# Attention stage on eight cores: the values of a causal head weighed in two bursts instead of four

### Which function is being tuned?

```python
# relative attention ("relative heads")
scores = (einsum('bihd,bjhd->bhij', Q, K) + einsum('bihd,ijd->bhij', Q, rel_k)) * inv_sqrt_dk
attn = softmax(scores)
ctx = einsum('bhij,bjhd->bihd', attn, V) + einsum('bhij,ijd->bihd', attn, rel_v)
...
# causal attention ("causal heads")
att = einsum('bhqd,bhkd->bhqk', q, k) / sqrt(hd)
att = where(tril(ones(T, T)), att, -inf)
y = einsum('bhqk,bhkd->bhqd', softmax(att), v)
```

### Which lines change?

In causal heads the values are now weighed in two bursts: tiles 0 to 2 at tile 4, and tiles 3 to 7 at tile 0 of the next head. Where a burst is due, the whole row of turns stands in front of it; elsewhere nothing of the row moves, except that no burst stands in it any more. Relative heads keep their bursts at even tiles, but head 10 starts with the five tiles of head 9, and head 26 with tiles 6 and 7 of head 25. After the last head's tile 7 five tiles are left instead of two. No instruction is added or taken away, and the order of the turns among themselves stays.

```diff
+    CAUSAL_WEIGHED = {0: 0, 4: 3}
...
     def weighed_after(n, j):
 
-        return n * NS + j if j % 2 == 0 else 0
+        if is_relative(n):
+            return n * NS + j if j % 2 == 0 else 0
+        return n * NS + CAUSAL_WEIGHED.get(j, -NS)
...
                     else:
                         score_keys(n, j)
-                        use_turns(row[0:1])
+                        if due:
+                            use_turns(row)
                         for at in due:
                             weigh_values(at // NS, at % NS)
-                        use_turns(row[1:])
+                        if not due:
+                            use_turns(row)
```

### What does the profiler show before the change?

One profiled execution on the slowest core, in us unless ns is written; L12 is line 12 of the kernel. 1 busy time (PEld: TensorE's weight loads), 2 busy tenths in 40 slices (PEclk: granted clock), 3 DMA queues, 4 the chain that ended last, 5 costly groups with the idle time before them and its releaser, 6 DMA issues. The chain is left out here.

```text
span 623.4 us, 14702 instructions; the slowest of 8 cores (618.3 to 623.4 us)
## 1 busy us (share of the span) xinstructions
PE 583.9 (94%) x5522; PEld 361.9 (58%) x5522; DVE 493.4 (79%) x1508; ACT 435.9 (70%) x728; POOL 252.3 (40%) x259
## 2 busy tenths in 40 slices
PE   4899999999999999999999999979998999889996
PEld 2455555445555555555555555457686787468794
DVE  6367888998888888888887577577789999887563
ACT  3855665548787878887878875647978788576613
POOL 4133447950556766765550002261139634110000
PEclk9999999999999999999999999989999999999999
DMA  6312556300544544445432227820192411000000
GB/s 143 114 31 91 209 194 177 92 21 23 158 147 128 159 135 124 123 126 162 140 123 66 65 77 149 153 72 30 22 325 68 136 34 35 1 2 1 2 1 10
DMA packets 66736, 60.26 MB, mean 97 GB/s; under 512 B 20786, under 2 KB 56393, under 8 KB 66537
## 3 DMA queue, kind: packets, MB, share of 16 engines
q1 hardware_dynamic: 66665, 59.32, 32.5%
HBM read 37.40 MB, written 21.46 MB: 94 GB/s over the span
## 5 line engine op out<-in xcount | busy, mean ns | idle before, releaser
L867 ACT ACTIVATE h_probs<-h_b_ps 128x1024 f32<-128x1024 f32 (+7 forms) x256 | 211.0, 838 | 101.9 <-PE h_b_ps L1094 58.5
L1065 PE MATMUL h_a_ps<-ks,q 96*128 96x512 bf16 (+3 forms) x544 | 158.5, 328 | 1.7 <-DVE h_part_max L914 0.9
L914 DVE TENSOR_REDUCE h_part_max<-h_a_ps 128x1 f32<-128x512 f32 (+4 forms) x320 | 151.5, 501 | 7.9 <-PE h_a_ps L1065 7.9
L894 DVE TENSOR_REDUCE h_part_max<-h_a_ps 128x1 f32<-128x512 f32 (+1 forms) x192 | 101.4, 552 | 41.8 <-PE h_a_ps L1068 20.0
L1163 PE MATMUL h_o_ps<-h_probs,vs 128*32 128x256 f32 (+7 forms) x1280 | 112.4, 311 | 0.3
L1103 PE MATMUL h_b_ps<-q,ks 99*128 99x128 bf16 (+2 forms) x448 | 89.8, 287 | 0.0
L1065 PEld LDWEIGHTS h_a_ps<-ks,q 96*128 96x128 bf16 x544 | 47.6, 97 | 66.4 <-DVE h_part_max L914 30.1
L908 DVE CUSTOM_DVE_ANT_0 h_near<-h_a_ps,rel_rows 128x160 f32<-128x160 f32 (+2 forms) x160 | 48.6, 304 | 17.6 <-PE h_a_ps L1065 17.6
L1658 DVE TENSOR_TENSOR e_mid_pair<-e_mid,e_mid_pair 128x512 fp32r<-128x512 f32 x64 | 55.6, 913 | 6.0 <-ACT e_mid_pair L1543 5.4
L1163 PEld LDWEIGHTS h_o_ps<-h_probs,vs 128*32 128x32 f32 x1280 | 46.4, 109 | 20.3 <-ACT h_probs L867 8.6
L1092 PE MATMUL h_b_ps<-q,ks 99*128 99x512 bf16 (+1 forms) x192 | 52.9, 332 | 4.7 <-DMA q<-h_neg_maxT 3.5
(11 more groups left out here) (347 smaller groups left out, 1056.0 us busy)
## 6 DMA issues: line engine op xcount, KB each, us to landing
rel_rows<-rel SPq DMA_DIRECT2D x16, 768.0 KB, 4.8
window<-h_win SPq DMA_DIRECT2D x16, 768.0 KB, 3.6
rel<-by_distance SPq DMA_DIRECT2D x8, 520.0 KB, 4.0
e_w<-in_exp_w SPq DMA_DIRECT2D x16, 256.0 KB, 4.1
by_distance<-gates SPq DMA_DIRECT2D x8, 512.0 KB, 4.1
by_distance<-window SPq DMA_DIRECT2D x8, 504.0 KB, 5.6
by_distance<-in_mats SPq DMA_DIRECT2D x1, 2647.5 KB, 14.4
split<-h_win SPq DMA_DIRECT2D x3, 768.0 KB, 4.0
```

The lines of the kernel that those rows point to most:

```text
L867: nc.scalar.activation(probs[:, j, lo:S], b_ps[j % 2][:, lo:S], ACT.Exp).then_inc(exp_done, 1)
L894: last = nc.vector.tensor_reduce(parts[:, hf:hf + 1], ps[:, 0:hi - lo], AX.X, ALU.max)
L914: last = nc.vector.tensor_reduce(parts[:, part:part + 1], ps[:, a - lo:b - lo], AX.X, ALU.max)
L1065: last = nc.tensor.matmul(ps[:, a - lo:b - lo], lhs, ks[0:AROWS, u, kind, a:b], start=(m == 0), stop=False, skip_group_check=True)
```

### How fast was the old version?

| what | value |
|---|---|
| median of 3 runs | 628.74 us (627.73 to 631.57) |
| the profiled execution | 625.07 us, span 623.4 us on its slowest core |
| spans of the eight cores | 618.3 to 623.4 us, granted clock 0.994 to 0.997 |
| busy share of the span | PE 94%, DVE 79%, ACT 70%, POOL 40% |

### What was predicted before the run?

The bound turns from TensorE alone into the three banks between it and VectorE. 5.86 + 0.25 + 0.15 = +6.3 us on the profiled 625.07 gives 631.4, plus 3.7 for the runs' median: 635.0 us; range 630.5 to 638.5.

### Did it help?

New time over old: 1.0125, so slower.

Measured together on one chip, four executions each: the changed kernel 636.2 us (634.19 to 640.16), the kernel before 630.15 us (627.73 to 645.59), ratio 1.0125 with a 95% interval of 1.0073 to 1.0177. The forecast was 635.0 from 628.74, a ratio of 1.010. So the change costs time: the interval leaves out 1, and its middle lies just beyond the 1% that the prediction named as the line between a change and none. Some executions of any of these kernels run several per cent longer, whatever the kernel; ratios rest on the undisturbed ones.

The account below looks back on a forecast made before the run.

Parts of the forecast that it names:

- S: Turn of the sums, at tile 2 of a steady head; ready at 3.70 us, held 0.47 us for a bank.
- M: Turn of the maxima, at tile 2 of a steady head; ready at 4.49 us, held 0.36 us for a bank.
- p11: Last of a head's twelve row-score pieces, p0 to p11; TensorE ready at 8.57 us, waits 0.22 us.
- The switches: TensorE's way in and out of a weighing burst; two bursts fewer give 2 x 0.25 = 0.49 us a causal head.
- VectorE ahead of p8: Steady head, before the ninth row-score piece: VectorE idle 1.35 us, where the trace before has 0.70.
- Head 0 to head 2: Head 0 loses its 0.72 us wait as maxima land earlier, -0.82 us; heads 1 and 2 together lose +1.25.
- Heads 10 to 25: Relative heads: head 10 takes head 9's five tiles, +0.2 us; the rest carry the delay along, unpaced by outside transfers.
- Heads 26 to 28: Transfers hide the order's cost; only head 31's load starts later, +0.25 us; without that cover another 2.
- The end of the stage: Of head 29's 0.58 us loss and the longer last burst, between 0.10 and 0.55 us stays; taken as +0.15.
- The first: Rival: VectorE keeps up and only the removed switches count; -4.6 us, 624.1; chance 0.12.
- The second: Rival: late transfer of the maxima on top, +1.6 us at heads 4 to 6 and 29; 636.6; chance 0.18.
- The third: Rival: delay taken back later, at heads 8 and 9 and in the last stage; +4.0 us, 632.7; chance 0.15.

Follow-up runs that it names:

- the merging alone: Changed kernel with its two bursts, but one turn in front of a burst and the rest behind: 635.3 us, ratio 1.006, pitch 8.97.
- the short maxima: Changed kernel with VectorE's maxima of two causal pieces over 128 of 512 columns: 632.96 us in one execution, pitch 8.41.
- The order alone: Kernel before with its four bursts, but the whole row of turns in front of each: 636.89 us, ratio 1.0107, pitch 9.09.
- the last kernel: Kernel before with three bursts and sums at tile 3 only in heads 3-7 and 26-29, loads begun earlier throughout: 625.24 us, ratio 0.9944.
- the early loads: Changed kernel with SyncE's loads waiting for the last head's key scores, not its weighing: 633.55 us, ratio 1.0075.

### Why the prediction came out right, and where it was off

**Holds and pitch.** Predicted: S held 0.47, M 0.36, p11 0.22, p1 0.19, pitch 9.07. Measured by the same steps: 0.57, 0.37, 0.21 and 0.17, pitch 9.14. The mechanism is shown from both sides, by taking VectorE's work away (8.41) and by taking only the order (9.09). The term that was too small is S: I let it start 0.06 us after VectorE's end, as the piece in the earlier trace rows does, and called that "the very same wait". It is not: S starts 0.15 after p3 ends (87.18 to 87.33), and M 0.15 after p4 ends (87.18 + 0.68 = 87.86 to 88.01); M's own hold, counted from S, is right because both start late by the same. The upper end that I had named, 0.15, holds there; p11 does resume 0.06 after p8 (91.19 + 0.68 = 91.87 to 91.93). That is 0.07 a head, 0.28 of the 1.35 us that were missing in the sum. (One reading was miscounted without effect: the small steps that hold VectorE for 0.53 us together are six rows in the view, not five.)

**The switches.** In the pitch the two bursts fewer are worth nothing here: 9.14 against 9.09. On TensorE's own list they are. Taken less its holds, read by the same steps, a head is 7.82 us in the changed kernel (9.14 less 1.32), 7.82 in the merging alone (8.97 less 0.57, 0.37 and 0.21) and 7.82 with the short maxima (8.41 less 0.59). That is 0.47 under 8.29, where the prediction had 0.49. The order alone, with four bursts, comes to 8.15 by the same working (9.09 less 0.57 and 0.37), so against that order the two bursts are worth 0.33. A burst fewer thus saves 0.16 to 0.24, a little under the 0.25 that I gave it, and the holds ate it. In the last kernel, where TensorE does set the pace, the head is 0.16 shorter with one burst fewer. Its steps show the way out saved (0.14) and the way in (0.09), and 0.07 lost elsewhere: one step to the keys' scores takes 0.13 instead of 0.06.

**VectorE ahead of p8.** Predicted idle 1.3 to 1.4, measured 1.24. Right in kind, 0.1 high: VectorE ends p7 0.16 later than walked (88.92 + 1.02 - 83.08 = 6.86 instead of 6.70) and p8 arrives only 0.06 later.

**Head 0 to head 2.** -0.88 and +1.16 against -0.82 and +1.25; head 1 starts at 54.59, with no wait for its maxima. But that head 0 fits is luck of the core. The rows of the kernel before, the start of head 0 on core 0 and on core 1:

```profile
44.71:48.50 3.79, 3.79 (x37) 2.04 (x38) 3.07 (x9) 2.64 (x3) 3.65 (x3) 1.00 0.21 56
45.76:49.60 3.84, 3.84 (x15) 1.83 (x15) 2.26 (x5) 1.94 (x2) 3.70 (x3) 0.56 0.19 51
```

On core 1 TensorE was granted 0.56 there, so for most of this stretch the lower of its two levels (1.2 and 2.4 GHz), before the change and after it; on core 0 it was granted 1.00. Both had waited about 0.5 us for maxima just before (0.51 and 0.53), at a granted clock of 1.00; why only one of them fell stays open. Head 0 takes 9.99 to 10.06 us on three cores of the kernel before and 8.45 to 8.49 on the other five; 9.16 to 9.18 on three cores of the changed one and 8.19 or 8.20 on the other five. At the full clock the change is therefore worth -0.27 and not -0.88. The wait for the maxima goes there too (0.71), but M comes only 0.30 earlier in the head on core 0 (5.48 after its start instead of 5.78), where it comes 0.91 earlier on core 1; on both it then waits 0.74 for VectorE's small steps. The prediction took one core's rows for the kernel's.

**Head 7.** + 0.91 against + 0.85, and shown to be the loads by moving them alone.

**Heads 8 and 9.** + 0.90 and + 0.38, as walked.

**Heads 10 to 25.** + 0.54 against + 0.20. The cores differ here: 219.33 to 220.51 us in the changed kernel, 219.15 to 219.77 before, and 219.28 to 219.40 on all eight with the early loads. So + 0.2 is what the least delayed cores show, and the rest goes when the loads come early; "no outside transfer paces them" was too strong. Which wait passes it on stays open.

**Heads 26 to 28.** + 0.58 against + 0.25. The cover by transfers held (2 us were at stake), but less of it than I took. Head 28 alone takes 8.80 to 9.94 us on the eight cores before and 9.15 to 10.48 after, so a third of a microsecond on one core says little. With early loads it takes 9.14 on three cores, where head 29 starts without a wait and S and M are held in it as in a steady head (the banks), and 9.78 to 10.90 on the other five, where head 29 waits 0.47 to 1.60 us for its maxima. The expected 9.2 came true on three cores of eight.

**The end of the stage.** This step failed. I took + 0.15 of 0.10 to 0.55 because "the last transfer waits for M alone". It measured + 0.62. The profile names another chain: VectorE waits 4.64 us for the sums of head 30 (411.48, 3.70 before), only then forms the distances, and GpSimd's mask at 413.38 waits for VectorE, no longer for a transfer as at 406.10 in the earlier trace rows. From the start of head 29 to those sums it takes 18.64 us instead of 17.47, + 1.17; from them to the last reciprocal 6.50 instead of 7.05, because the wait for the transfer is gone: + 0.62 in all. So the transfer's wait had room for 0.55 of the delay, where the prediction let it take up nearly all. Six of the eight cores of the changed kernel show that mask waiting for VectorE, the other two still a transfer. No experiment singled this out; it rests on these rows.

**The rivals.** The first, VectorE keeps up, needed p3 freed by 3.51 us into the head; it was at 4.10 (87.18 less 83.08). The second put 1.6 us on heads 4 to 6 and 29; their starts on core 1 show no wait for maxima at heads 4 to 6 (the store leaves 6.14 us into a head, where the rival had 5.9), early loads left heads 4 to 6 at 9.14 to 9.15, and head 29 did not get shorter by them (8.97, then 9.15). The third, delay taken back later, found the opposite: every stretch behind head 9 added some. The Trainium skill, Perfetto Trace Analysis, Optimization Strategy, reads a gap that repeats on the engine that should be saturated as a possible sign of too little SBUF or PSUM for the next tile. The prediction applied it to VectorE's gap of 0.70, which is not that engine. For TensorE, by that rule, the trace agrees: it had no such gap before, and has 0.41 and 0.28 in every steady head after, where VectorE's gap is 1.24. But another order relieved the same three banks without a fourth one.

### What carries over to other kernels?

Work that doesn't use a ring of buffers, standing between the turns that do, is time for the consumer: before gathering it into longer stretches, walk both engines through the ring and ask who frees the buffer of the third turn after. A fixed cost saved on an engine counts only while that engine sets the pace. And a wait on a transfer can hide another engine's backlog, so price its removal with the next stretch included. Last, read a stretch on more than one core before taking its length for the kernel's.

### What was not expected of the hardware?

TensorE does not come back from a wait for a bank equally fast for every turn: 0.06 us after VectorE's end for a piece of scores (91.93), 0.15 for the turns of the sums and of the maxima (87.33, 88.01). The kernel with the order alone has the same 0.15 at both (p3 ends at 94.69 there and S starts at 94.84, p4 ends at 95.37 and M starts at 95.52). The cause stays open, since no run varied it.
